# A streamed row-normalised matrix product: one ring loop on each converting engine, W of the last tiles loaded early, row sums taken from the added parts, three engines scaling

**Trace summary.** The page is one execution under the profiler, slowest core; times in us unless marked ns, Lnnn a source line. Parts: engine busy times, 40 slices in busy tenths (PEclk is TensorE's granted clock), DMA queues, the critical chain, the costliest instruction groups (busy, mean ns, idle before and its releaser), DMA issues.

```text
span 144.1 us, 2875 instructions
## 1 busy us (share of the span) xinstructions
PE 105.7 (73%) x785; PEld 99.3 (69%) x785; DVE 97.2 (67%) x242; ACT 96.5 (67%) x71; POOL 4.8 (3%) x15
## 2 busy tenths in 40 slices
PE   0400899959596795959597695959689998889990
PEld 0400998858495785848596684849587987789970
DVE  0304569586574849578474859668479898999993
ACT  3204569596684849577584859668486986699891
POOL 1000000000000000000000000000000000000083
PEclk9999999999999999999999999999999999999997
DMA  7899999999989898989898989898999999999923
GB/s 230 369 392 468 422 438 453 407 468 392 476 384 476 384 484 376 491 369 491 369 491 369 491 369 491 369 491 369 419 435 425 425 425 430 422 403 404 394 76 116
DMA packets 4853, 58.16 MB, mean 404 GB/s; under 512 B 542, under 2 KB 1182, under 8 KB 2674
## 3 DMA queue, kind: packets, MB, share of 16 engines
q1 hardware_dynamic: 4706, 57.93, 95.2%
q10 hardware_dynamic: 144, 0.20, 0.4%
HBM read 57.60 MB, written 0.52 MB: 403 GB/s over the span
## 4 chain that ended last, share of the span: by engine, by line
DMA 73%; PE 10%; DVE 6%; issue 3%; ACT 3%; DVEq 1%; SPq 1%; POOLq 0%; POOL 0%; ACTq 0%
DMA xw<-loop 73%; PE acc L419 10%; ACT x_ring L261 3%; DVE dve_out L311 2%; DVE parts L304 1%; DVE y_sum L370 1%; DVE row_sum L364 1%; DVE parts L306 1%; SPq L201 1%; POOL y L189 0%; POOLq L81 0%; DVE row_sum L367 0%; DVEq L304 0%; SPq L194 0%; DVEq L346 0%
## 5 line engine op out<-in xcount | busy, mean ns | idle before, releaser
L419 PE MATMUL acc<-parts,x_ring 128*128 128x258 f32 (+1 forms) x744 | 100.1, 291 | 34.7 <-ACT x_ring L261 27.4
L419 PEld LDWEIGHTS acc<-parts,x_ring 128*128 128x128 f32 (+1 forms) x744 | 94.2, 194 | 40.4 <-issue 31.6
L261 ACT ACTIVATE x_ring<-xw 128x2048 fp32r x36 | 67.7, 1910 | 36.2 <-POOLq L184 26.6
L311 DVE SCALAR_TENSOR_TENSOR dve_out<-xw 128x1024 bf16 x46 | 56.1, 1220 | 0.0
L304 DVE CAST parts<-xw 128x256 fp32r (+1 forms) x56 | 15.1, 269 | 35.1 <-POOLq L184 26.3
L306 DVE TENSOR_TENSOR parts<-xw,parts 128x256 fp32r<-128x256 f32 (+1 forms) x56 | 21.2, 378 | 4.7 <-DVE parts L304 0.3
L270 ACT ACTIVATE x_ring<-xw 128x1024 fp32r x20 | 19.5, 1047 | 4.6 <-POOLq L184 4.6
L189 POOL TENSOR_SCALAR y<-y_sum,row_sum 128x128 f32<-128x128 f32 x7 | 4.4, 642 | 136.3 <-DVE row_sum L367 136.3
L284 ACT ACTIVATE x_last<-x_final 128x640 fp32r<-128x640 f32 (+2 forms) x9 | 5.5, 673 | 0.5 <-DMA x_final<-ends 0.4
L419 PE MATMUL acc<-parts_last,x_last 128*128 128x258 f32 x40 | 5.5, 291 | 0.0
L419 PEld LDWEIGHTS acc<-parts_last,x_last 128*128 128x128 f32 x40 | 5.0, 189 | 0.4 <-ACT x_last L284 0.2
(11 more groups left out here) (17 smaller groups left out, 3.6 us busy)
## 6 DMA issues: line engine op xcount, KB each, us to landing
xw<-loop SPq DMA_DIRECT2D x12, 3456.0 KB, 26.1
xw<-loop SPq DMA_DIRECT2D x2, 1728.0 KB, 27.2
xw<-loop SPq DMA_DIRECT2D x1, 2880.0 KB, 25.7
xw<-loop SPq DMA_DIRECT2D x1, 2304.0 KB, 25.5
xw<-loop SPq DMA_DIRECT2D x3, 576.0 KB, 26.8
x_final<-ends SPq DMA_DIRECT2D x5, 320.0 KB, 22.9
xw<-loop SPq DMA_DIRECT2D x1, 1152.0 KB, 26.7
x_final<-ends SPq DMA_DIRECT2D x1, 640.0 KB, 27.9
```

What stands on the lines that cost most here:

```text
L261: nc.scalar.activation(x_ring[:, slot(s):slot(s) + UNIT, :], xw[:, bass.ds(at, UNIT), 0:B], ACT.Copy).then_inc(x_ready, UNIT)
L311: return nc.vector.scalar_tensor_tensor(tiles(dve_out[0:rows, buf, 0:n * f // 2], n), low(words[:, :, 0:f // 2]), 0.0, low(words[:, :, f / ...
L419: return nc.tensor.matmul(acc[:, b, 0:N], x, parts, start=first, stop=last)
```

**Old kernel.**

| | before |
|---|---|
| device time, median of 3 (lowest to highest) | 146.09 us (146.06 to 146.14) |
| profiled execution, its own time | 145.95 us |
| its span | 144.1 us |
| busy: PE / VectorE / ScalarE / GpSimd | 105.7 / 97.2 / 96.5 / 4.8 us |
| HBM traffic over the span | 403 GB/s, 57.60 MB read |
| GB/s in the last 10 of 40 slices of 3.6 us | 425 425 425 430 422 403 404 394 76 116 |
| granted TensorE clock, mean | 0.994 |

**Reference program.**

```python
# entity_idxs: (1024, 12500) of 0.0 and 1.0, W: (128, 12500), both float32
def _L0_rec_ref(entity_idxs, W):
    entities = jnp.einsum('be,le->bl', entity_idxs, W)
    s = jnp.sum(entity_idxs, axis=1)
    s_safe = jnp.where(s != 0, s, 1.0)
    scale = jnp.where(s != 0, 1.0 / s_safe, 1.0)
    return entities * scale[:, None]
```

**Patch.** The loops of ScalarE and VectorE over the ring become one loop of units of two tiles each; only ScalarE's very last unit is converted tile by tile. The pieces of the tail become 4, 4, 4, 2, 2, 2, 1, 1 tiles. W of the last tiles is loaded behind the first piece and split by VectorE ahead of the loop. The columns of ones move behind each part (one of them zero), so that the addition of the parts also gives the row sum; for the single banks the row sum is still read from PSUM. The x of the last two banks is loaded and converted in other shares. One more of the checks of the last tiles moves from ScalarE to VectorE, and ScalarE scales banks 5 and 6. The code of the skipped path moves from SyncE's queue to ScalarE's.

```diff
-TAIL = (5, 4, 3, 3, 2, 1, 1, 1)
+TAIL = (4, 4, 4, 2, 2, 2, 1, 1)
-W_LAST_BEHIND = MAIN // PIECE - 1
+W_LAST_BEHIND = 0
-FINAL = ((0, 2, 0, LAST),) + tuple((b, b + 1, 0, LAST) for b in range(2, 7)) + ((7, 8, 0, 4), (7, 8, 4, LAST))
+FINAL = ((0, 2, 0, LAST),) + tuple((b, b + 1, 0, LAST) for b in range(2, 7)) + ((7, 8, 0, 3), (7, 8, 3, LAST))
+CONVERTED = tuple((k, b, j0, j1) for k, (b0, b1, j0, j1) in enumerate(FINAL[:6]) for b in range(b0, b1)
+                  if b < 6) + ((5, 6, 0, 3), (5, 6, 3, LAST), (6, 7, 0, 3), (7, 7, 3, LAST))
+POOL_DONE = 3
-DVE_CHECKS = 5
+DVE_CHECKS = 6
...
-    N = SUM + 2 * L
+    PART = L + 1
+    N = 2 * PART
...
         def _(pool):
...
-            for d, (b0, b1) in enumerate(DONE[:-1]):
+            for d, (b0, b1) in enumerate(DONE[:POOL_DONE]):
...
         def _(act):
...
+            def unit(i, s):
+                u = SLOTS * i + s
+                act.wait_ge(tiles_in, UNIT * u + UNIT)
+                act.wait_ge(products_done, used(u - SLOTS))
+                nc.scalar.activation(x_ring[:, slot(s):slot(s) + UNIT, :],
+                                     xw[:, bass.ds(DEEP * i % RING + slot(s), UNIT), 0:B],
+                                     ACT.Copy).then_inc(x_ready, UNIT)
...
-            with act.Fori(0, MAIN // RING) as r:
-                with act.Fori(0, RING // DEEP) as i:
-                    for s in range(SLOTS):
-                        unit(RING * r, i, s)
-            with act.Fori(0, sum(TAIL) // DEEP) as i:
-                for s in range(SLOTS):
-                    unit_singly(MAIN, i, s)
+            with act.Fori(0, UNITS // SLOTS - 1) as i:
+                for s in range(SLOTS):
+                    unit(i, s)
+            unit(UNITS // SLOTS - 1, 0)
+            unit_singly(UNITS // SLOTS - 1, 1)
-            for k, (b0, b1, j0, j1) in enumerate(FINAL):
+            for k, b, j0, j1 in CONVERTED:
                 act.wait_ge(final_in[k], 16)
-                for b in range(b0, b1):
-                    nc.scalar.activation(x_last[:, b, j0:j1, :], x_final[:, b, j0:j1, :],
-                                         ACT.Copy).then_inc(x_last_ready, 1)
+                nc.scalar.activation(x_last[:, b, j0:j1, :], x_final[:, b, j0:j1, :],
+                                     ACT.Copy).then_inc(x_last_ready, 1)
...
+            for d, (b, _) in enumerate(DONE[POOL_DONE:-1], POOL_DONE):
+                act.wait_ge(inverse_done, d + 1)
+                act.wait_ge(y_summed, d + 1)
+                nc.scalar.activation(y[:, b, :], y_sum[:, b, 0:L], ACT.Copy,
+                                     scale=row_sum[:, b, 1:2]).then_inc(y_act_ready, 1)
...
         def _(dve):
...
-            with dve.Fori(0, MAIN // RING) as r:
-                with dve.Fori(0, RING // DEEP) as i:
-                    for s in range(SLOTS):
-                        unit(RING * r, i, s)
             dve.wait_ge(w_last_in, 16)
-            split(w_last[:, :, :], parts_last[:, :, :], MAIN // UNIT + 2).then_inc(parts_last_ready, 1)
-            with dve.Fori(0, sum(TAIL) // DEEP) as i:
+            split(w_last[:, :, :], parts_last[:, :, :], 2).then_inc(parts_last_ready, 1)
+            with dve.Fori(0, UNITS // SLOTS) as i:
                 for s in range(SLOTS):
-                    unit_singly(MAIN, i, s)
+                    u = SLOTS * i + s
+                    at = DEEP * i % RING + slot(s)
+                    dve.wait_ge(tiles_in, UNIT * u + UNIT)
+                    dve.wait_ge(products_done, used(u - SLOTS))
+                    split(xw[:, bass.ds(at, UNIT), B:ROW], parts[:, slot(s):slot(s) + UNIT, :],
+                          u + 3).then_inc(parts_ready, UNIT)
+                    dve.wait_ge(dve_checked, used(u - 2))
+                    low_sum(xw[:, bass.ds(at, UNIT), 0:B], u + 1, s).then_inc(dve_checked, 1)
...
+            def add_parts(d):
+                b0, b1 = DONE[d]
+                dve.wait_ge(bank_full, d + 1)
+                nc.vector.tensor_reduce(y_sum[:, b0:b1, :], acc[:, b0:b1, 0:N].rearrange("p b (k l) -> p b l k", k=2),
+                                        AX.X, ALU.add).then_inc(y_summed, 1)
+            def safe_sums(b0, b1):
+                sums = y_sum[:, b0:b1, L]
+                return nc.vector.scalar_tensor_tensor(row_sum[:, b0:b1, 0], sums, 0.0, sums, ALU.is_equal, ALU.add)
...
+            def add_pair(d):
+                add_parts(d)
+                dve.wait_ge(y_summed, d + 1)
+                safe_sums(*DONE[d]).then_inc(sum_step, 1)
+            def invert(d):
+                dve.wait_ge(sum_step, d + 1)
+                inverse(*DONE[d]).then_inc(inverse_done, 1)
+            def finish(d):
+                b = DONE[d][0]
+                dve.wait_ge(bank_full, d + 1)
+                words = acc[:, b, L:PART]
+                nc.vector.tensor_scalar(row_sum[:, b, 0:1], words, 0.0, words, ALU.is_equal,
+                                        ALU.add).then_inc(sum_step, 1)
+                add_parts(d)
+                invert(d)
             check(0)
             check(1)
             check(2)
-            finish(0)
+            add_pair(0)
             check(3)
-            finish(1)
+            invert(0)
             check(4)
+            add_pair(1)
+            invert(1)
             finish(2)
             finish(3)
+            check(5)
             finish(4)
             finish(5)
```

More of the change, by code:

```diff
@@ L18 @@
 MOST = 0x7F800000
-SUM = 2
 UNIT = 2
@@ L97, in rec_kernel @@
         dve_out = sb("dve_out", [P, 2, UNIT * B // 2], BF16)
-        act_out = sb("act_out", [P, 2, LAST * P], BF16)
+        act_out = sb("act_out", [P, LAST * P], BF16)
         one = sb("one", [P, 1], BF16)
@@ L101, in rec_kernel @@
         row_sum = sb("row_sum", [P, BANKS, 2], F32)
-        y_sum = sb("y_sum", [P, BANKS, L], F32)
+        y_sum = sb("y_sum", [P, BANKS, PART], F32)
         y = sb("y", [P, BANKS, L], F32)
@@ L138, in rec_kernel @@
         y_ready = sem("y_ready")
+        y_act_ready = sem("y_act_ready")
         y_last_ready = sem("y_last_ready")
@@ L176, in _ @@
         def _(pool):
-            nc.gpsimd.memset(parts[:, :, 0:SUM].bitcast(F32), 1.0)
-            nc.gpsimd.memset(parts_last[:, :, 0:SUM].bitcast(F32), 1.0)
+            nc.gpsimd.memset(parts[:, :, L:PART].bitcast(F32), 1.0)
+            nc.gpsimd.memset(parts[:, :, N - 1:N].bitcast(F32), 0.0)
+            nc.gpsimd.memset(parts_last[:, :, L:PART].bitcast(F32), 1.0)
+            nc.gpsimd.memset(parts_last[:, :, N - 1:N].bitcast(F32), 0.0)
             nc.gpsimd.memset(one[:, :], 1.0)
@@ L188, in _ @@
                 for b in range(b0, b1):
-                    nc.gpsimd.tensor_scalar(y[:, b, :], y_sum[:, b, :], row_sum[:, b, 1:2], None,
+                    nc.gpsimd.tensor_scalar(y[:, b, :], y_sum[:, b, 0:L], row_sum[:, b, 1:2], None,
                                             ALU.mult).then_inc(y_ready, 1)
@@ L212, in _, with unit_singly @@
             sp.dma_start(out_pairs[:, BANKS - 1:BANKS, :], y[:, BANKS - 1:BANKS, :]).then_inc(y_out, 16)
[L214 to L218, removed]
+            sp.wait_ge(y_out, 16 * (1 + len(STORES)))
+        @block.scalar
+        def _(act):
+            act.wait_ge(short_in, 16)
+            nc.scalar.activation(x_ring[0:short, SHORT_SLOT, :], xw_short[0:short, 0, 0:B],
+                                 ACT.Copy).then_inc(x_ready, 1)
+            def unit(i, s):
[5 more added lines that the diff above has]
+                                     ACT.Copy).then_inc(x_ready, UNIT)
+            def unit_singly(i, s):
+                u = SLOTS * i + s
+                act.wait_ge(products_done, used(u - SLOTS))
+                for j in range(UNIT):
+                    act.wait_ge(tiles_in, UNIT * u + j + 1)
+                    at = (UNIT * u + j) % RING
+                    nc.scalar.activation(x_ring[:, slot(s) + j:slot(s) + j + 1, :], xw[:, at:at + 1, 0:B],
+                                         ACT.Copy).then_inc(x_ready, 1)
+            with act.Fori(0, UNITS // SLOTS - 1) as i:
[4 more added lines that the diff above has]
+            for k, b, j0, j1 in CONVERTED:
+                act.wait_ge(final_in[k], 16)
+                nc.scalar.activation(x_last[:, b, j0:j1, :], x_final[:, b, j0:j1, :],
+                                     ACT.Copy).then_inc(x_last_ready, 1)
+            words = last_words(NC - 1)
+            nc.scalar.activation(act_out[:, 0:words.shape[1]], low(tiles(words, 1))[:, 0, :], ACT.Copy,
+                                 accum_out=low_max[:, UNITS + NC:1 + UNITS + NC]).then_inc(act_checked, 1)
+            for d, (b, _) in enumerate(DONE[POOL_DONE:-1], POOL_DONE):
[3 more added lines that the diff above has]
+                                     scale=row_sum[:, b, 1:2]).then_inc(y_act_ready, 1)
+            b0, b1 = STORES[-1]
+            act.wait_ge(y_ready, DONE[POOL_DONE - 1][1])
+            act.wait_ge(y_act_ready, len(DONE) - 1 - POOL_DONE)
```

(93 more changed lines are left out.)

**Forecast.** Transfers set the pace until the last loop tile lands; only the tail behind them can move. Terms +0.85 +0.2 -0.15 = +0.9 us, taken a little lower for small waits: 146.8 us, range 145.6 to 147.5.

**After the run.** Run time stayed within half a per cent, up by 0.23%.

The changed kernel takes 146.44 us (median of 15 runs, 146.31 to 146.69) against 146.14 us (15 runs, 145.81 to 146.44): ratio 1.0023, 95% interval 1.0015 to 1.0030, a little slower. Its profiled execution took 146.53 us with a span of 144.7 us (before: 145.95 us, 144.1 us).

What follows compares the result with a forecast made beforehand.

Steps and rivals of the forecast that it cites:

- Coarser pieces and pair conversions lose 0.85 us: Last loop tiles: tiles 88 and 89, loaded and converted as one, make TensorE finish at 135.65 us against 134.8 us before.
- The loads land as before: Loads up to the last loop tile: transfers set the pace and the change moves the same bytes; no term in the sum.
- The merged loops lie off the path: Conversion loops of ScalarE and VectorE: merging them was claimed to lie off the path; no term in the sum.
- W's early split lies off the path: VectorE ahead of its loop: splitting W earlier was claimed to lie off the path; no term in the sum.
- The added check costs 0.4 us and the cheaper pair sums give back 0.2 us: VectorE behind the first full banks: new check about +0.4 us, cheaper pair sums about 0.2 us back, +0.2 in the sum.
- ScalarE's share of the scaling takes GpSimd off the end: Final scaling: GpSimd's queue leaves the end, worth 0.15 us, as VectorE's own bank ends just ahead of it.
- The other side, 145.7 us by a shorter finish alone: Tail: pairs land earlier or ScalarE feeds TensorE without the gap; only the shorter finish shows, about 145.7 us; faster 0.24.

Runs made afterwards that it cites:

- the version with the fine tail: Changed kernel with the old tail pieces (5, 4, 3, 3, 2, 1, 1, 1) and tile-by-tile conversion on both engines put back: 146.08 us, ratio to before 1.0001.

**Why the prediction was right, and where it was right by luck.**

The change made the kernel slower by 0.30 us (146.14 to 146.44 us). The main cause is the coarse tail: with the old pieces and the conversions tile by tile put back, the changed kernel takes 146.08 us, 0.36 us less. Those 0.36 us are the difference of two larger effects:

- ScalarE's conversions in units of two tiles hold TensorE back. As the only edit on the kernel before they cost 1.24 us (146.11 to 147.35 us).
- VectorE's loop in units of two makes its program shorter, so that a transfer of its instructions, which took one DMA engine from the loads at 117.4 us, falls behind them. With the program made longer by 64 idle fills the transfer is back inside the loads and the changed kernel takes 147.19 us, 0.75 us more.

By these versions the coarse tail costs 1.11 us (146.08 to 147.19 us, the transfer inside the loads in both, though not at the same place) and 0.75 us of it come back. The rest of the sum: everything but the tail and the added check, -0.19 us (146.11 to 145.92); the check on VectorE, +0.16 us (to 146.08, not clear of the noise); the coarse tail with all it brings, +0.36 us (to 146.44).

The terms depend on what else is in place. With the coarse tail the check is worth 0.39 us (146.05 us with it given back). ScalarE's pairs together with the coarse pieces cost 0.58 us where the transfer lies behind the loads in both versions and the checks stand early (145.52 to 146.10 us), and 0.35 us where it lies in the x of the last tiles in both (145.94 to 146.29 us). The coarse pieces alone were not run.

Step by step:

- *Coarser pieces and pair conversions lose 0.85 us, TensorE gets tiles 88 and 89 near 131.5 us and ends the loop tiles at 135.65 us.* The trace has 131.46 us, and the last products begin at 135.36 us (134.69 us before; some 0.3 us of that distance belong to the two profiled executions, whose times differ by 0.58 us where the medians differ by 0.30 us). The waits were not the ones named: the forecast let that pair's landing set the time, but ScalarE's wait before it (0.53 us) was ended by TensorE. The ring of converted x holds two units, so ScalarE refills one only when TensorE has left it, and TensorE then waits 0.27 to 0.33 us for a conversion of 1.92 us. The term has no one size: 0.35 to 1.24 us by the runs above, 1.11 us in the sum.
- *The loads land as before.* This step, tacit in the sum, was wrong. The last tile landed 27.78 us after the last six-tile piece instead of 28.51 us in the version with the fine tail. This returned 0.75 us, and it is the larger part of why +0.3 us was measured where +0.7 us was forecast. That the forecast came no further off is luck: it had the tail's cost too low by 0.26 us and this gain not at all.
- *The merged loops lie off the path.* Wrong for the merged loop of VectorE, for the same reason: no instruction of it is on the path, but the length of the code it makes is. *W's early split lies off the path*: right, 146.10 us against 146.11 us with it alone.
- *The added check costs 0.4 us and the cheaper pair sums give back 0.2 us.* Right for this kernel: VectorE's stretch from the first full banks to the last scaling grew from 5.38 to 5.64 us, and giving back the check alone brought 0.39 us.
- *ScalarE's share of the scaling takes GpSimd off the end.* Right as to order: ScalarE's store left at 142.08 us, 0.36 us ahead of the last one; its 0.15 us was not measured alone. All of the change but tail and check is worth 0.19 us.
- *The other side, 145.7 us by a shorter finish alone.* The version with the fine tail and the check given back, 145.92 us, shows half of it, and with VectorE in pairs and the checks put early it is 145.52 us (ratio 0.9964, 0.9951 to 0.9976), faster than both kernels.

Why so small a transfer costs so much can be read from the trace's single packets. The transfer of 8 KB takes one of the 16 DMA engines 0.32 us, and the load packet right behind it takes 1.18 us where the 255 others of its size take 0.52 to 0.53 us. By these times that engine falls 0.98 us behind, and at the end of the loads, between 137.75 and 138 us, a single engine is at work in the kernel before and none in the changed one. Taken together it is the explanation that fits, since the records don't name the engine. What stays open is why that packet takes 0.66 us longer, and why the price of ScalarE's pairs varies as it does.

**What to carry to other kernels.**

Where transfers, a converting engine and TensorE run one behind the other with a ring of only two units, keep the conversion fine at the end of the stream: fewer, larger instructions cost 0.35 to 1.24 us here (the lower figure with coarser pieces) though they need less engine time (1.91 us for two tiles, 1.05 us for one). When the stream is the bound, look at the instruction queues in each stretch of the profile, since the length of a program (VectorE's here) can move a fetch into the loads or out of them, and compare landings from one kernel to the next before calling two loads the same. Put bookkeeping where an engine waits (the checks put earlier brought 146.44 to 146.10 us here), but not behind the last store if a branch hangs on it.

**Hardware behaviour that was not expected.**

- **A transfer of instructions delays loads.** 64 one-column fills on VectorE, done by 3.06 us while it waited for data, made the kernel 0.65 and 0.75 us slower in two versions, by moving one 8 KB transfer of queue q14 from 138.5 us or later to between 5 and 8 us. It takes one DMA engine 0.32 us, and the load packet that starts as it ends took 0.66 us longer than its like, in these versions (1.69 against 1.03 us) as in the kernel before (1.18 against 0.52 us). The Trainium skill (Runtime: NRT & Kernel Launch, section Instruction fetch mechanics) says that each sequencer fills its instruction memory in blocks of 256 instructions over a DMA queue of its own, and calls the cost of crossing a block mostly hidden. The place of the transfer, moved by 64 instructions of VectorE alone, agrees with the first, but not the size: the page gives 16 KiB a block, and the one measured here is of 8 KB. On the cost the measurement decides: with the 16 engines at work on loads it wasn't hidden.
- **The end waits for the branch too.** From the end of the reduction whose result the engines read and branch on to the end of the span were 1.57 us, and with the checks behind the last scaling these set the end at 145.1 us, though the last store had been issued at 141.43 us. How much of the 1.57 us is the branch itself no run separates.
